# Graph network, node stage: ScalarE issues the stores of x1 and of the node rows

### Which function is being tuned?

```python
# layer 0
edge_input = concatenate([x[src], edge_attr_32])
messages   = gelu(edge_input @ mW1 + mb1) @ mW2 + mb2
gates      = sigmoid(gelu(edge_input @ gW1 + gb1) @ gW2 + gb2)
aggregated = segment_sum(messages * gates, dst)
update     = gelu(concatenate([x, aggregated]) @ uW1 + ub1) @ uW2 + ub2
y          = x + layernorm(x + update) * ln_g + ln_b
x1         = layernorm(y)
# layer 1: attention over edges
q, k, v = x1[dst] @ Wq + bq, x1[src] @ Wk + bk, x1[src] @ Wv + bv
score   = exp(clip((k * q / sqrt(12) * (edge_attr_96 @ We + be)) summed per head, -5, 5))
h       = segment_sum(v * score, dst) / (segment_sum(score, dst) + 1e-6)
out     = layernorm(x1 + h)
```

### What was edited?

SyncE no longer stores x1 and the node rows. ScalarE issues the store of the node rows of group i - 6 in its step i, behind the wait for the norms and ahead of the activations of x1; and it issues the store of x1 of group i - 4 in the same step in which it made it, behind a wait for its own last activation and ahead of the scaling of the node rows and the Gelu. Its sweep has one more step, for the last store. SyncE's sweep ends 6 steps sooner. The wait on `out_made` moves from ahead of x1's activations to the store. Sizes, buffers and arithmetic stay.

```diff
@@ -342,18 +342,8 @@
                             sp.wait_ge(agg_added[t][j], needs[t])
                     sp.wait_ge(zeros_stored, 16 * ZSTEPS)
                     sp.dma_start(agg_in[:, s, :], node_rows(agg_d, i + 2)).then_inc(agg_loaded[s], 16)
-                if inner or 5 <= i < NGROUPS + 5:
-                    sp.wait_ge(x1_made, i - 4)
-                    if isinstance(i, int) and i == NGROUPS + 4:
-                        sp.wait_ge(x1_stored[s], slot_total(s))
-                    sp.dma_start(node_rows(x1_d, i - 5), x1o[:, 1 - s, :]).then_inc(x1_stored[1 - s], 16)
-                if inner or i >= 6:
-                    sp.wait_ge(out_made, i - 5)
-                    if isinstance(i, int) and i == NGROUPS + 5:
-                        sp.wait_ge(out_stored[1 - s], slot_total(1 - s))
-                    sp.dma_start(node_rows(out, i - 6), oo[:, s, :]).then_inc(out_stored[s], 16)
-
-            sweep(sp, -3, NGROUPS + 6, 9, 10, update_step, XSLOTS)
+
+            sweep(sp, -3, NGROUPS, 5, 4, update_step, XSLOTS)
 
 
             def tail_row(k, node):
@@ -705,28 +695,37 @@
                     if inner or i >= 0:
                         act.wait_ge(x_centred, i + 1)
                     act.activation(xT, ps[0:D, 0:2, :], ACT.Copy).then_inc(xT_copied, 1)
-                if inner or i >= 4:
+                if inner or 4 <= i < NGROUPS + 5:
                     act.wait_ge(norms_ready, i * 2)
+                if inner or i >= 6:
+                    act.wait_ge(out_made, i - 5)
+                    if isinstance(i, int) and i == NGROUPS + 5:
+                        act.wait_ge(out_stored[1 - s], slot_total(1 - s))
+                    act.dma_start(node_rows(out, i - 6), oo[:, s, :]).then_inc(out_stored[s], 16)
                 if inner or 4 <= i < NGROUPS + 4:
                     if inner or i >= 6:
                         act.wait_ge(x1_stored[s], per_slot(i - 6, s))
-                        act.wait_ge(out_made, i - 5)
                     for j in range(NJ):
                         o = act.activation(x1o[:, s, j * D:(j + 1) * D], y[:, s, j * D:(j + 1) * D], ACT.Identity,
                                            bias=nshift[:, k, j:j + 1], scale=nscale[:, k, 1, j:j + 1])
                     o.then_inc(x1_made, 1)
                 def output(a, b):
-                    if inner or i >= 5:
+                    if inner or 5 <= i < NGROUPS + 5:
                         for j in range(a, b):
                             o = act.activation(oo[:, 1 - s, j * D:(j + 1) * D], x1o[:, 1 - s, j * D:(j + 1) * D], ACT.Identity,
                                                scale=nscale[:, k, 2, j:j + 1])
                         if b == NJ:
                             o.then_inc(out_made, 1)
 
-                if inner or i >= 5:
+                if inner or 5 <= i < NGROUPS + 5:
                     if inner or i >= 7:
                         act.wait_ge(out_stored[1 - s], per_slot(i - 7, 1 - s))
                     act.wait_ge(x1_made, i - 4)
+                if inner or 4 <= i < NGROUPS + 4:
+                    act.wait_ge(x1_made, i - 3)
+                    if isinstance(i, int) and i == NGROUPS + 3:
+                        act.wait_ge(x1_stored[1 - s], slot_total(1 - s))
+                    act.dma_start(node_rows(x1_d, i - 4), x1o[:, s, :]).then_inc(x1_stored[s], 16)
                 output(0, NJ // 2)
                 if inner or i + 1 < NGROUPS:
                     act.wait_ge(node_summed, i + 2)
@@ -735,7 +734,7 @@
                     act.activation(nT[0:D, 1 - s, :].rearrange("p (b c) -> p b c", b=2), ps[0:D, 2:4, :], ACT.Gelu, bias=ub1s[:, 0:1]).then_inc(node_gelu, 1)
                 output(NJ // 2, NJ)
 
-            sweep(act, -1, NGROUPS + 5, 8, 6, update_step)
+            sweep(act, -1, NGROUPS + 6, 8, 7, update_step)
 
             def attend_step(i, q, inner):
                 s = q % 2
```

### What did one profiled run look like?

The page is one execution under the profiler, slowest core; times in us unless marked ns, Lnnn a source line. Parts: engine busy times, 40 slices in busy tenths (PEclk is TensorE's granted clock), DMA queues, the critical chain, the costliest instruction groups (busy, mean ns, idle before and its releaser), DMA issues. The chain is left out here.

```text
span 1945.4 us, 25934 instructions
## 1 busy us (share of the span) xinstructions
PE 1102.6 (57%) x5213; PEld 680.8 (35%) x5213; DVE 951.4 (49%) x4295; ACT 692.9 (36%) x1522; POOL 936.7 (48%) x979
## 2 busy tenths in 40 slices
PE   2311149995121269999899985112277862148874
PEld 1100025552000038777777764001133330023331
DVE  2000014442000026988999887300288870149997
ACT  0000015452000023777777666300144440025553
POOL 7777710005777440333334433677344447644445
PEclk9555559997555569999999887555699885569997
DMA  5222215663111132555555553322244431113341
GB/s 113 65 59 59 55 44 180 190 187 109 49 48 48 31 96 78 178 184 184 197 181 193 185 156 124 112 56 56 53 105 107 118 99 55 36 58 106 113 125 50
DMA packets 174572, 206.36 MB, mean 106 GB/s; under 512 B 105195, under 2 KB 119596, under 8 KB 174505
## 3 DMA queue, kind: packets, MB, share of 16 engines
q1 hardware_dynamic: 140565, 159.21, 26.3%
q0 software_dynamic: 31200, 45.93, 10.0%
q10 hardware_dynamic: 2740, 0.60, 0.2%
HBM read 101.23 MB, written 77.58 MB: 92 GB/s over the span
## 5 line engine op out<-in xcount | busy, mean ns | idle before, releaser
L450 POOL DMA_INDIRECT rows<-agg_d,dst_at x194 | 184.3, 950 | 325.7 <-DMA agg_d<-node_work 267.8
L434 POOL DMA_INDIRECT agg_d<-rows,put_at x196 | 188.1, 960 | 291.7 <-issue 255.1
L472 POOL DMA_INDIRECT out<-rows,put_at x196 | 190.8, 974 | 158.0 <-ACT rows L750 93.5
L465 POOL DMA_INDIRECT node_work<-agg_d,src_i x194 | 183.3, 945 | 168.1 <-DMA x_in<-node_work 112.2
L849 DVE SCALAR_TENSOR_TENSOR ps<-hidden,ps 96x512 f32<-96x512 f32 x49 | 33.9, 692 | 417.8 <-ACT hidden L694 266.0
L534 PE MATMUL ps<-hidden,mW2s 97*96 97x512 f32 x98 | 62.9, 728 | 291.4 <-ACT hidden L679 176.4
L425 POOL DMA_INDIRECT rows<-in_x,src_i x195 | 189.9, 974 | 63.2 <-issue 60.5
L614 PE MATMUL ps<-nT,Wks 96*96 96x512 f32 x98 | 63.0, 729 | 222.8 <-issue 123.0
L715 ACT ACTIVATE node_work<-node_work,nshift,nscale 128x96 f32<-128x96 f32 x392 | 145.6, 454 | 95.7 <-DVE nshift L972 87.7
L760 ACT ACTIVATE nT<-ps 96x512 f32<-96x512 f32 x99 | 56.4, 591 | 258.3 <-remote 149.2
L483 PE MATMUL ps<-ident,x_in 128*96 128x128 f32 x588 | 82.7, 277 | 80.0 <-DMA ea<-in_edge_attr 58.0
(11 more groups left out here) (150 smaller groups left out, 2499.7 us busy)
## 6 DMA issues: line engine op xcount, KB each, us to landing
agg_d<-zeros SPq DMA_DIRECT2D x40, 480.0 KB
x_in<-in_x SPq DMA_DIRECT2D x49, 384.0 KB
node_work<-agg_d SPq DMA_DIRECT2D x49, 384.0 KB
agg_d<-node_work SPq DMA_DIRECT2D x49, 384.0 KB
out<-node_work SPq DMA_DIRECT2D x49, 384.0 KB
mask<-cont_d SPq DMA_DIRECT2D x49, 208.0 KB
ein<-rows SPq DMA_DIRECT2D x49, 192.0 KB
mask<-cont_d SPq DMA_DIRECT2D x49, 192.0 KB
```

The lines of the kernel that those rows point to most:

```text
L434: pool.indirect_dma_start(agg_d, rows_at(put_at, g, j), rows[:, g * EJ + j, :], None).then_inc(agg_added[g % 2][j], 16)
L450: pool.indirect_dma_start(rows[:, g * EJ + j, :], None, x1_d, rows_at(dst_at, g, j)).then_inc(xd_gathered[g % 2][j], 16)
L465: pool.indirect_dma_start(ahead[:, g % AHEAD, j, :], None, x1_d, rows_at(src_i, g, j)).then_inc(x1s_gathered[g % 2][j], 16)
L472: pool.indirect_dma_start(out, rows_at(put_at, g, j), rows[:, g * EJ + j, :], None, bounds_check=N - 1, oob_is_err=False).then_inc(out_sca ...
```

### How fast was the old version?

| what | us |
|---|---|
| time, median of 3 runs | 1952.0 (1947.83 to 1954.85) |
| profiled execution: time | 1947.06 |
| profiled execution: span | 1945.4 |

### Faster or slower?

The edit cost 0.94% of the run time.

| what | before, us | after, us |
|---|---|---|
| median of 10 runs | 1952.8 (1940.6 to 1965.6) | 1973.4 (1955.4 to 1987.1) |
| profiled execution: time | 1947.06 | 1958.21 |
| profiled execution: span | 1945.4 | 1956.4 |
| first Gelu to last Gelu of the node stage | 735.77 to 1197.19 | 734.60 to 1205.09 |
| last x1 written | 1232.50 | 1241.44 |

The ratio of fast runs is 1.0094, with a 95% interval of 1.0053 to 1.0135; the run of 1987.1 us was a slow one and is not in it. The profiled execution after is among the quickest of its kernel, so the two profiles show 11.0 us of the difference and not the 20 us between the medians. Of these 11.0 us the stretch from the first to the last Gelu has (1205.09 - 734.60) - (1197.19 - 735.77) = 9.1 us.

What follows compares the result with a forecast made beforehand. The prediction took a ring through VectorE and ScalarE (nshift, x1, overwriting of y) to bind the node stage. It summed 1952.0 + 5.4 + 2 = 1959.4 and predicted 1959 us, range 1945 to 1981.

Steps and rivals of the forecast that it cites:

- the direction: Whole kernel: predicted slower, 1959 us; chance of slower 0.56, within 0.3% 0.27, faster 0.17.
- the ring: Node stage: VectorE's nshift, ScalarE's x1, then VectorE's overwriting of y bind the steady step of about 9.4 us.
- the price of the issue: Node rows' store, between the wait for the norms and x1: moves x1 and all behind it by 0.46 us.
- The mis-sized term: Node steps: 0.79 us of slack absorbs most of the issue; 0.12 us a step left, 45 steps, 5.4 us.
- The gathers were taken for harmless: Node stage: only GpSimd's gathers wait for stored x1, with idle time to spare; no size given.
- the later Gelu: x1's store, after VectorE's release, delays only the Gelu by another 0.46 us, mostly taken by TensorE's spare time.
- The end of the stage: End of node stage, where ScalarE alone sets the pace: two or three last pairs of issues add about 2 us.
- The other side: Stores land earlier, gathers and edge stage begin about 6 us sooner, slack takes all issues: 1946 us; faster 0.17.

### Why the direction was right and the size too small

**What the change costs.** The kernel went from 1952.8 to 1973.4 us, ratio 1.0094 (1.0053 to 1.0135); the forecast was 1959 us, in a range of 1945 to 1981. The main cause is that each node step became longer, by 0.41 us in the median (9.41 to 9.82), because ScalarE now issues two stores between operations that others wait for. One stands in the ring on which a step turns: VectorE makes nshift, ScalarE writes x1 with it, VectorE may then overwrite y and makes the next nshift. With the store of the node rows ahead of x1, x1 starts 0.83 us behind nshift and not 0.35 (medians), and the shortest step goes from 8.60 to 9.05 us. The ring is shown as the limit where GpSimd's gathers were kept out of the node stage: the median step was 8.63 us with SyncE's stores and 9.14 us with ScalarE's, VectorE waited for x1 in each of 33 steps, and the stretch from the first to the last Gelu grew by 20.0 us, from 412.15 to 432.13. With the gathers in place, as in the kernel that was timed, the same loss shows elsewhere, as told below, and how it comes about there is only in part shown.

**The ring was named rightly, the price of the issue with some luck.** The prediction took nshift, x1 and the overwriting of y for the limit, and one issue ahead of x1 for 0.46 us on it; measured were 0.45 us on the shortest step, 0.48 on the median distance, and 0.51 on the median step without gathers. The 0.46 us were the length of an issue's record at the start of the kernel; in the node stage such a record has 0.34 us, and the rest of the delay lies around it. With only the node rows' store on ScalarE the kernel took 1962.8 us, ratio 1.0057 (1.0029 to 1.0085), and its shortest step was 9.05 us. With both stores moved ahead of the wait for the norms, where ScalarE idles, the ratio was 1.0031 (0.9997 to 1.0066) and the shortest step 8.56 us: so far as these intervals tell, the place costs more than the act of issuing.

**The mis-sized term.** It was held that 0.79 us between the end of x1 and its use by VectorE would swallow most of the issue, and that 0.12 us a step would be left, 5.4 us in 45 steps; no row or sum gave the 0.12. The median step grew by 0.41 us, over three times that. Up to the 46th of 53 steps the profiled kernel had fallen 16.3 us behind the one before, and only a single long step of 15.83 us, which the other had alone, brought it back to 9.1 us between the first and the last Gelu. What looked like slack was VectorE being late itself: it had 25.3 us of gaps, from 0.3 to 2.4 us each, that end about 1.0 us behind a gather. They are not spare time beside the ring. Without gathers in the stage the gaps and the slack were gone together, and the change cost 0.51 us a step. With gathers it cost 0.41, and 0.34 with the node rows' store alone (9.75 after 9.41). So at most a third was swallowed in these executions, where three quarters had been set down. It is not the same for every delay: one more activation of 0.19 us ahead of x1 raised the shortest step by 0.19 us and the median step by only 0.04.

**The gathers were taken for harmless.** The prediction gave GpSimd idle time to spare and left it there. But its gathers start when x1 lands, and the change moves that store: it was issued 9.05 us behind the end of x1 by SyncE, in the median, and is issued 0.17 us behind it by ScalarE. From 790 to 1160 us VectorE's gaps behind gathers went from 25.3 to 36.2 us, and that growth lies in its long gaps ahead of a step's first statistics, from 7.7 to 20.1 us in 350 us, at which TensorE's sums had been ready for 2.3 us or more. Its waits for x1 itself grew by only 1.7 us. With x1's store alone on ScalarE, which leaves the ring alone (shortest step 8.61 us), the kernel still took 1963.4 us, ratio 1.0059 (1.0025 to 1.0093). By the middle values each of the two stores alone costs almost 0.6% and both 0.94%. How the loss of the full change divides between the ring, the gathers and the later Gelu is open.

**The later Gelu.** The prediction let TensorE's spare time take it. With no gathers in the stage that is what happened: the Gelu came later, TensorE waited for it in 32 steps, and VectorE waited for x1 alone. With gathers it was not tried apart from x1's store, so whether part of the 0.59% is the Gelu's is open.

**TensorE's clock.** Its granted clock from 800 to 1100 us was 0.94 before and 0.90 after. It does not explain the loss: in the kernel after no wait of VectorE from 800 to 1150 us ended on TensorE (2.2 us before), and with the gathers kept out the change cost its 20.0 us at 1.00 and 0.99.

**The end of the stage.** Set down were 2 us for the last pairs of issues, where ScalarE alone sets the pace. From the last Gelu to the last x1 it is 1232.50 - 1197.19 = 35.3 us before and 36.4 us after, 1.0 us more.

**The other side.** The way to a faster kernel was that x1 would land earlier and GpSimd and the edge stage start sooner. In the middle of the stage the store did go out 8.9 us sooner behind its x1. But it is the last one that the edge stage waits for, and SyncE had already issued that 0.03 us behind the last x1 (ScalarE: 0.16 us). From the last x1 to the first gather at the sources it was 11.1 us in both kernels. The last x1 was written 8.9 us later instead, and from there to the end it is 712.9 us before and 715.0 after.

### What carries over to other kernels?

Before an issue moves to a compute engine, look at what stands behind it on that engine: between a wait that ends late in every step and the operation that another engine needs, a step can pay most of it (here 0.41 us of 0.51). A short distance between a result and its use is slack only if the user is not late for a reason that moves along; the shortest steps in the trace (8.60 us here, against a median of 9.41) show the ring without it, and a delay that they don't show is one that the ring doesn't carry. What the shortest step grew by was close to the median for the whole change (0.45 and 0.41 us), but not for parts of it: 0.01 and 0.35 with x1's store alone, 0.19 and 0.04 with one small activation more. And a store that releases gathers on GpSimd is not free to move, even where nobody waits for the gathers. Where single steps of 13 to 21 us come and go from one execution to the next, as here, one profile of each kernel can understate a change by half: compare the steps, and not only the length of the stage.

### What was not expected of the hardware?

While GpSimd gathers, other engines can stand still, for about 1 us at a time. The timeline of the kernel after from 964 to 972 us shows the last gather of a step and the gap:

```profile
966.86 0.95 POOL L440 DMA_INDIRECT rows<-agg_d,dst_at  x1 [0.30 <-issue]
...
967.38 0.43 DVE L886 TENSOR_SCALAR nvar<-nv 128x24 f32<-128x24 f32 x1
967.47 0.34 DVE L928 BATCH_NORM_STATS2 bn<-ps 128x6 f32<-128x96 f32 x1
968.03 0.71 SPq L344 DMA_DIRECT2D node_work<-agg_d  x1
968.80 0.18 DVE L888 TENSOR_SCALAR nroot<-nvar 128x24 int32<-128x24 int32 x1 [0.99 <-DVE nvar L886]
```

The gather ends at 966.86 + 0.95 = 967.81 and VectorE goes on at 968.80, 0.99 us later; L886, in the median 0.16 us, is stretched to 0.43. With the gathers out of the stage one gap in 370 us was left, of 0.4 us, where there had been 41. It was GpSimd's work that did it, then; by which means the trace does not tell. The Trainium skill, on the page "SBUF — State Buffer", section "Who interferes with whom", states that VectorE and GpSimd share one pair of SBUF ports under an exclusive lock, which `tensor_scalar` and operations with two SBUF inputs can ask for. The trace agrees in that 20 of the 41 gaps before end on one of the three TENSOR_SCALAR lines. It does not account for the longest gaps: those of the kernel after, 9 with 20.1 us, end on a BATCH_NORM_STATS2 that reads PSUM, which is neither kind of operation. Nor does it account for the hold of about 1.0 us beyond the gather's own record.

Nor is it VectorE alone. In the kernel with both stores in ScalarE's idle time, TensorE stood ten times for 0.8 us or more with nothing in the profile that it waited for, 12.1 us in all from 790 to 1160 us (for example 1.18, 1.19 and 1.10 us between matmuls of one group from 919.49 to 923.76, while gathers ran); in the kernels before and after it never did. SyncE seems to be held along: its load of `agg_d` follows its load of x by 3.7 us in the kernel before, in the median of the 24 steps in which no sums of TensorE that it could wait for fell between the two, and by 2.0 us in the 39 steps with the gathers out of the stage.

An issue on ScalarE showed as 0.34 us in the node stage, and cost 0.45 to 0.51 us ahead of x1; what makes up the difference the trace does not show. Behind x1, where ScalarE waits for its own last activation ahead of the store, the way to the Gelu grew by 0.66 us (from 0.97 to 1.63).
